# Macaron block on one core: another order at the start of the first feed-forward stage, and earlier LayerNorm moments in the attention

## The edit

At the start of the first feed-forward stage ScalarE rounds the first transposed input before it sums |w2|. The mean matmul of w2 moves from ahead of the first `h` block to ahead of the third, and VectorE reduces the sums of w2 after it has quantised all of w1. The four `is_lt` operations on w2 go from GpSimd to VectorE, and GpSimd's first residual addition no longer comes behind them. In the first chunk ScalarE makes all eight `g_hi` copies and VectorE none. In the attention the statistics and moments of batches 2 and 3 are taken at the beginning of the first period, ahead of the rope of batch 0, where they stood in its second half.

```diff
--- before.py
+++ after.py
@@ -25,6 +25,7 @@
 GROUPS = HEADS // 4
 BY_ACT = (0, 2, 4)
 BY_DVE = (1, 3, 5, 6, 7)
+MORE_BY_ACT = FC - len(BY_ACT)
 LN_EPS = 1e-5
 QUANT_EPS = 1e-8
 MASKED = -1e30
@@ -241,11 +242,8 @@
                         pool.wait_ge(bias_in, 32)
                         pool.tensor_scalar(b2h[:], b2f[:], 0.5, None, ALU.mult).then_inc(b2_ready, 1)
 
-                        pool.wait_ge(s_thr, 4)
-                        for k in range(4):
-                            pool.tensor_scalar(tern[1][:, k * 512:(k + 1) * 512], raw[1][:, k * 512:(k + 1) * 512],
-                                               thr[:, 1, 1:2], None, ALU.is_lt).then_inc(s_low, 1)
                         pool.wait_ge(b2_ready, 1)
+                        pool.wait_ge(s_quant, 1)
 
                     def residual(c):
 
@@ -286,22 +284,26 @@
                                                            ALU.is_gt, ALU.subtract).then_inc(s_quant, 1)
                             if half == 0:
                                 split_xt(dve, 0)
-
-                                dve.wait_ge(s_fold2, 4)
-                                nc.vector.tensor_reduce(wtot[:, 1:2], wsum2[:], AX.X, ALU.add).then_inc(s_tot, 1)
+                        dve.wait_ge(s_fold2, 4)
+                        nc.vector.tensor_reduce(wtot[:, 1:2], wsum2[:], AX.X, ALU.add).then_inc(s_tot, 1)
                         threshold(1)
 
-                    def low_part(gc, f):
-                        if f in BY_ACT:
-                            dve.wait_ge(ghi_act, len(BY_ACT) * gc + BY_ACT.index(f) + 1)
+                    def low_part(gc, f, first):
+                        if first:
+                            dve.wait_ge(ghi_act, f + 1)
+                        elif f in BY_ACT:
+                            dve.wait_ge(ghi_act, len(BY_ACT) * gc + MORE_BY_ACT + BY_ACT.index(f) + 1)
                         else:
-                            dve.wait_ge(ghi_s, len(BY_DVE) * gc + BY_DVE.index(f) + 1)
+                            dve.wait_ge(ghi_s, len(BY_DVE) * (gc - 1) + BY_DVE.index(f) + 1)
                         nc.vector.tensor_tensor(g_lo[:, f, :], g[:, f, :], g_hi[:, f, :].bitcast(F32), ALU.subtract)\
                           .then_inc(glo_s, 1)
 
                     def ternary_w2(k):
 
                         piece = slice(k * 512, (k + 1) * 512)
+                        if k == 0:
+                            dve.wait_ge(s_thr, 4)
+                        nc.vector.tensor_scalar(tern[1][:, piece], raw[1][:, piece], thr[:, 1, 1:2], None, ALU.is_lt).then_inc(s_low, 1)
                         dve.wait_ge(s_low, k + 1)
                         nc.vector.scalar_tensor_tensor(tern[1][:, piece], raw[1][:, piece], thr[:, 1, 0:1],
                                                        tern[1][:, piece].bitcast(F32), ALU.is_gt, ALU.subtract)\
@@ -315,14 +317,16 @@
                                 dve.wait_ge(x_in, 16 * c + 32)
                             ln_stats(following)
                         for f in range(FC):
-                            if f in BY_DVE:
+                            if first and f < 2:
+                                ternary_w2(f)
+                            if f in BY_DVE and not first:
                                 dve.wait_ge(g_ready, 4 + FC * gc + f + 1)
                                 nc.vector.tensor_copy(g_hi[:, f, :], g[:, f, :]).then_inc(ghi_s, 1)
                             if f > 0:
-                                if first and f % 2 == 1:
-                                    ternary_w2(f // 2)
-                                low_part(gc, f - 1)
-                        low_part(gc, FC - 1)
+                                if first and f in (2, 3):
+                                    ternary_w2(f)
+                                low_part(gc, f - 1, first)
+                        low_part(gc, FC - 1, first)
                         if following is not None:
                             ln_apply(dve, following, n)
                         dve.wait_ge(xb_ready, gc + 1)
@@ -351,25 +355,31 @@
 
                     def chunk(c, more):
                         gc = c + base
+                        first = phase == 0 and isinstance(c, int) and c == 0
                         for f in range(FC):
                             act.wait_ge(h_ready, FC * gc + f + 1)
                             nc.scalar.activation(g[:, f, :], h_bank[f % 4][:], ACT.Gelu, bias=b1c[:, f:f + 1]).then_inc(g_ready, 1)
-                            if f - 1 in BY_ACT:
+                            if f - 1 in BY_ACT or (first and f > 0):
                                 act.wait_ge(g_ready, 4 + FC * gc + f)
                                 nc.scalar.copy(g_hi[:, f - 1, :], g[:, f - 1, :]).then_inc(ghi_act, 1)
+                        if first:
+                            act.wait_ge(g_ready, 4 + FC * gc + FC)
+                            nc.scalar.copy(g_hi[:, FC - 1, :], g[:, FC - 1, :]).then_inc(ghi_act, 1)
                         if more:
                             round_xt(act, c + norm + 1)
 
                     if phase == 0:
 
+                        round_xt(act, 0)
                         act.wait_ge(w2_in, 32)
                         for k in range(4):
                             nc.scalar.activation(g[:, k, :], raw[1][:, k * 512:(k + 1) * 512], ACT.Abs,
                                                  accum_out=wsum2[:, k:k + 1]).then_inc(s_fold2, 1)
-                        round_xt(act, 0)
                         act.wait_ge(bias_in, 32)
                         act.wait_ge(s_fold2, 4)
-                    with act.Fori(0, LAST) as c:
+                    if phase == 0:
+                        chunk(0, True)
+                    with act.Fori(1 - phase, LAST) as c:
                         chunk(c, True)
                     chunk(LAST, phase == 0)
                     if phase == 0:
@@ -379,6 +389,11 @@
 
                 @block.tensor
                 def _(pe):
+                    def mean_of(m):
+                        pe.wait_ge(s_tot, m + 1)
+                        nc.tensor.matmul(y_bank[m][:, 0:1], ones_mean[:], wtot[:, m:m + 1], start=True, stop=True)\
+                          .then_inc(s_mean, 1)
+
                     def chunk(c, more):
                         gc = c + base
                         n = c + norm
@@ -386,6 +401,8 @@
                         pe.wait_ge(xt_hi_s, KC * n + KC)
                         pe.wait_ge(xt_lo_s, KC * n + KC)
                         for f in range(FC):
+                            if f == 2 and first:
+                                mean_of(1)
                             if f == FC // 2 and first:
 
                                 pe.wait_ge(s_quant, 2)
@@ -419,12 +436,8 @@
 
                     if phase == 0:
                         pe.wait_ge(const_ready, 15)
-                        for m in range(2):
-                            pe.wait_ge(s_tot, m + 1)
-                            nc.tensor.matmul(y_bank[m][:, 0:1], ones_mean[:], wtot[:, m:m + 1], start=True, stop=True)\
-                              .then_inc(s_mean, 1)
-                            if m == 0:
-                                transpose_x(pe, 0)
+                        mean_of(0)
+                        transpose_x(pe, 0)
 
                         pe.wait_ge(s_quant, 1)
                         chunk(0, True)
@@ -602,8 +615,16 @@
                 pool.wait_ge(mid_s, 2 * b + t + 1)
                 pool.tensor_tensor(parts[par][:, t, 2, :], rest[:, t, :], parts[par][:, t, 1, :], ALU.subtract).then_inc(low_s, 1)
 
+            def normals(p):
+                pair = p.turn(5)
+                pool.wait_ge(stat_s, CT * pair)
+                normaliser(pool, mom_s, rstd_s, pair - 1, CT)
+
             def step(p, h):
+                opening = p.known and p.p == FIRST
                 if h == 0:
+                    if opening:
+                        normals(p)
                     if p.has(1):
                         pad(p)
                         split_max(p, 0)
@@ -619,10 +640,8 @@
                     if p.has(3):
                         low(p, 0)
                         low(p, 1)
-                    if p.par == 1 and p.has(5, 2, BATCH - 2):
-                        pair = p.turn(5)
-                        pool.wait_ge(stat_s, CT * pair)
-                        normaliser(pool, mom_s, rstd_s, pair - 1, CT)
+                    if p.par == 1 and p.has(5, 2, BATCH - 2) and not opening:
+                        normals(p)
 
             pool.memset(m_parts[:], 0.0).then_inc(zeroed, 1)
             pool.memset(zero[:], 0.0).then_inc(zeroed, 1)
@@ -703,9 +722,12 @@
                                         res[:, bass.ts(b, QT), :], ALU.add).then_inc(wo_done, 1)
 
             def step(p, h):
+                opening = p.known and p.p == FIRST
                 if p.has(1):
                     maxima(p, h)
                 if h == 0:
+                    if opening:
```

(1 more changed line is left out.)

## The computation

```python
def _bit_quant(w):
    scale = jnp.maximum(jnp.mean(jnp.abs(w)), EPS)
    w_ternary = jnp.clip(jnp.round(w / scale), -1.0, 1.0)
    return w + jax.lax.stop_gradient(w_ternary - w)
...
w1q = _bit_quant(w1)                      # 1024 x 256
w2q = _bit_quant(w2)                      # 256 x 1024
h = jax.nn.gelu(jnp.einsum('bsd,fd->bsf', x, w1q) + b1, approximate=False)
return jnp.einsum('bsf,df->bsd', h, w2q) + b2
...
x = x + 0.5 * _L0_ffn_ref(_layernorm(x), w1, b1, w2, b2)
x = x + _L0_attn_ref(_layernorm(x), Wq, Wk, Wv, Wo)   # RoPE, causal softmax, 16 heads of 16
x = x + 0.5 * _L0_ffn_ref(_layernorm(x), w1, b1, w2, b2)
```

## Baseline

| | before |
|---|---|
| median of three runs | 651.38 us (648.69 to 651.41) |
| profiled execution, its own time | 651.7 us |
| its span | 649.7 us |
| TensorE (PE) busy over the span | 601.7 us (93%) |
| PE busy in the stretch 27 to 36 us, granted clock | 6.22 of 9.00 us, 0.81 |
| PE busy in the stretch 50 to 150 us, granted clock | 98.59 of 100.00 us, 1.00 |
| PE busy in the stretch 165 to 180 us, granted clock | 7.86 of 15.00 us, 0.77 |
| first matmul of `h` | starts at 17.28 us; from 19.14 to 20.84 us four of them, one block |
| ScalarE sums of w2 (four pieces) | 12.37 to 14.93 us |
| VectorE idle between the two stages | 156.79 to 159.34 us |

### Profiler output for the unedited kernel

One profiled execution on the slowest core, in us unless ns is written; L12 is line 12 of the kernel. 1 busy time (PEld: TensorE's weight loads), 2 busy tenths in 40 slices (PEclk: granted clock), 3 DMA queues, 4 the chain that ended last, 5 costly groups with the idle time before them and its releaser, 6 DMA issues. The chain is left out here.

```text
span 649.7 us, 17478 instructions
## 1 busy us (share of the span) xinstructions
PE 601.7 (93%) x6340; PEld 503.8 (78%) x6340; DVE 454.9 (70%) x914; ACT 334.5 (51%) x589; POOL 253.0 (39%) x447
## 2 busy tenths in 40 slices
PE   1899999998679999999999999999998799999997
PEld 1688888887457787887878788788675588888886
DVE  5967777776477776776767767677663377777764
ACT  2434444443215666655666557665656344444442
POOL 5843334441545443344433434333212233333330
PEclk9979999999889999999999999999999899999999
DMA  8420000000585665456554565555610000000001
GB/s 277 143 66 1 0 0 0 0 1 6 157 236 148 171 176 166 129 150 192 151 152 136 147 195 148 149 144 151 195 53 3 1 32 32 32 32 32 32 32 33
DMA packets 71139, 63.41 MB, mean 98 GB/s; under 512 B 4130, under 2 KB 64322, under 8 KB 71106
## 3 DMA queue, kind: packets, MB, share of 16 engines
q1 hardware_dynamic: 69922, 62.81, 33.4%
q10 hardware_dynamic: 1184, 0.14, 0.2%
HBM read 33.03 MB, written 29.36 MB: 96 GB/s over the span
## 5 line engine op out<-in xcount | busy, mean ns | idle before, releaser
L650 DVE TENSOR_REDUCE mx<-bank 128x2 f32<-128x512 f32 (+1 forms) x192 | 124.1, 688 | 39.7 <-PE bank L820 39.6
L399 PE MATMUL bank<-w2q,g_hi 128*128 128x256 f32 x512 | 125.7, 286 | 3.1 <-DVE g_lo L299 2.8
L356 ACT ACTIVATE g<-bank,b1c 128x512 f32<-128x512 f32 x128 | 88.3, 690 | 70.3 <-PE bank L394 66.9
L399 PE MATMUL bank<-w2q,g_lo 128*128 128x256 f32 x512 | 123.8, 283 | 0.0
L749 ACT ACTIVATE probs<-bank 128x512 f32<-128x512 f32 x192 | 111.9, 597 | 16.6 <-PE bank L820 9.2
L399 PEld LDWEIGHTS bank<-w2q,g_hi 128*128 128x128 f32 x512 | 97.7, 191 | 4.8 <-DVE w2q L306 1.9
L399 PEld LDWEIGHTS bank<-w2q,g_lo 128*128 128x128 f32 x512 | 97.8, 191 | 0.7
L299 DVE TENSOR_TENSOR g_lo<-g,g_hi 128x512 fp32r<-128x512 f32 x128 | 86.1, 704 | 3.5
L394 PE MATMUL bank<-xt_hi,w1q 128*128 128x512 f32 x256 | 81.7, 401 | 1.5 <-PEq L504 1.5
L394 PE MATMUL bank<-xt_lo,w1q 128*128 128x512 f32 x256 | 81.4, 399 | 0.0
L820 PE MATMUL bank<-k,q 99*64 99x128 bf16 (+1 forms) x1024 | 74.7, 246 | 0.0
(11 more groups left out here) (98 smaller groups left out, 1018.4 us busy)
## 6 DMA issues: line engine op xcount, KB each, us to landing
qk_slots<-parts SPq DMA_DIRECT2D x32, 384.0 KB, 3.5
q<-qk_slots SPq DMA_DIRECT2D x32, 384.0 KB, 4.0
k<-qk_slots SPq DMA_DIRECT2D x32, 384.0 KB, 4.8
qk_slots<-parts SPq DMA_DIRECT2D x32, 256.0 KB, 3.0
res<-x SPq DMA_DIRECT2D x8, 512.0 KB, 3.6
qk_slots<-parts SPq DMA_DIRECT2D x32, 128.0 KB, 3.2
out<-res SPq DMA_DIRECT2D x8, 512.0 KB, 2.9
w1f<-w1t SPq DMA_DIRECT2D x2, 512.0 KB, 6.5
```

The costliest lines, as they stand in the source:

```text
L356: nc.scalar.activation(g[:, f, :], h_bank[f % 4][:], ACT.Gelu, bias=b1c[:, f:f + 1]).then_inc(g_ready, 1)
L399: last = nc.tensor.matmul(y_bank[t % 2][:, 0:D], part[:, f, t * P:(t + 1) * P], w2q[:, f, :], start=f == 0 and part is g_hi, stop=f == FC ...
L650: nc.vector.tensor_reduce(o, i, AX.X, ALU.max).then_inc(s_done, 1)
```

## A guess before measuring

TensorE bounds the steady feed-forward part, but in the first chunk it waits for VectorE. The last g_lo 2.4 us earlier plus 0 for the attention gave -2.4 us, 649.0 us, range 646.4 to 651.4 us.

## Measured

The edit hardly moved the run time (-0.47%).

The kernel with the change takes 647.40 us (median of 11 runs, 645.36 to 649.73) against 651.38 us before (11 runs, 648.69 to 653.13). The ratio is 0.9953 with a 95% interval of 0.9932 to 0.9973: about 3.1 us less (0.0047 x 651.38), between 1.8 and 4.4. The profiled execution after has a span of 644.1 us, before 649.7 us. That difference of 5.6 us is larger than either, so it has to be cut into stages before it is believed.

A forecast was written before the change was run, and what follows sets the result against it.

The forecast's parts named there:

- undisturbed rows of 0.64 us a `g_lo`: First chunk, VectorE after the thresholds: eight g_lo of 0.64 us each, within 11.3 us of work mostly without waits.
- The step that failed: First chunk: GpSimd's 7.04 us held back the ternary pieces; the change removes it, adding four VectorE is_lt of 0.4 us each.
- The sum of VectorE's queue: First chunk: 11.3 us of VectorE work from the thresholds on; last g_lo ends near 32 us, 2.4 us earlier.
- The thresholds: First chunk: they come at about 20.5 us instead of 18.9, the mean of w2 being behind two blocks of 1.7 us.
- The clock, a missing term: Counted only in the slower case: TensorE's longer idle stretch ahead of the scores costs 1.5 us at the lower clock.
- the normalisation of batch 2: Attention: it no longer waits for the moments, taking up to 5.6 us out of VectorE's and TensorE's path.
- 0: Attention half's gain: batch 0's scores wait for keys by DMA, a chain that hardly moves; TensorE just waits longer there.

## Looking back

### Why the prediction came close, and what it missed

The forecast was 649.0 us, 2.4 us less, all of it from the first chunk of the first stage. Measured are 647.4 us, by the ratio 3.1 us less (1.8 to 4.4). The place was right and the size near. The reason given for it was wrong in its main part, and two terms were missing. That the total came out near is partly luck: the two traces have 3.2 us for VectorE's queue and 1.7 us for TensorE's clock, less 0.6 us in the attention, 4.3 us in all, where the forecast had 2.4 us for the queue and nothing for the other two. The 3.1 us of the repeated runs lie between the two sums.

**The main cause.** Before, GpSimd added the bias to the residual of the first chunk (128x1024) just when VectorE formed `g_lo`, and one `g_lo` then took 2.88 us instead of 0.68. That put off the end of the chunk, and TensorE, waiting for `g_lo`, fell to the slow clock. The order of the change brings that addition forward, from 26.1 to 14.6 us. The kernel before with only this moved took 647.5 us, 0.9958 of before (0.9943 to 0.9973), about 2.7 us less. The changed kernel with only this put back took 651.6 us, 1.0016 of before (1.0001 to 1.0032). The prediction named neither the addition nor the 3.48 us that two `g_lo` took in the timeline before. It came near the measured end because it summed the new queue from undisturbed rows of 0.64 us a `g_lo`, and so took the blocked one out without noticing it.

**The step that failed:** that GpSimd's 7.04 us of `is_lt` on w2 held the ternary pieces back, and that taking them over was part of the gain. With the `is_lt` put back on GpSimd alone, VectorE waited for it 0.39 and 0.37 us, and the kernel kept its gain (0.9945 of before, 0.9928 to 0.9962). Taking them over costs VectorE four times 0.5 us, which is about what it saves: those two waits, and three ternary operations of 1.17 to 1.18 us instead of 0.75 beside GpSimd.

**The sum of VectorE's queue.** Forecast was 2.4 us earlier, measured 3.2 us (last `g_lo` at 31.13 instead of 34.36 us). By the distances of the starts in the two traces: 2.2 us for the blocked `g_lo`, 2.4 us for the five casts that ScalarE took (0.7 of it because two of them ran beside GpSimd's `is_lt`), 1.5 us for a wait for the second GELU ahead of the first cast, 0.4 us for a ternary operation that took 1.17 instead of 0.75 us beside GpSimd, less 2.1 us for the four `is_lt` and 1.2 us for the later mean: 3.2 us. The thresholds came at 20.2 us, forecast 20.5. With the five casts put back alone the last `g_lo` ended 1.9 us later in the trace, so VectorE's queue and not ScalarE is the limit there; ScalarE's last copy in the changed kernel ended at 28.4 us. The repeated runs don't show these 1.9 us: that kernel took 0.9957 of before (0.9940 to 0.9973), the whole change 0.9953. What the casts are worth in the kernel's time stays open.

**The clock, a missing term.** Before the change TensorE was busy for only 1.35 of the 3 us from 29 us, and then its clock was at 0.50 from about 32.5 to 39.4 us; after, it was busy for 2.99 us there and the clock stays at 1.00. From the last `g_lo` to the end of the chunk this is worth 1.7 us in the two traces, and up to the attention 1.5 us in the kernel with only the residual moved. The Trainium skill, "TensorE: Matmul & The Clock Gate", Part 1, describes two states, 1.2 and 2.4 GHz, set by how busy the array has been lately; the granted clock of 0.50 and 1.00 in the stretches from 29 to 41 us agrees. The profile before had a clock of 0.81 from 27 to 36 us, and the prediction counted the clock only as something to lose, not to win.

**The attention.** That the normalisation of batch 2 would lose its wait of 5.6 us and the scores still not begin sooner was right: TensorE waits 8.59 us for the keys instead of 1.00 us. But "0" was a little too good. The attention half alone took 1.0024 of before (1.0008 to 1.0040), 1.6 us more. In the traces the scores begin 23.1 us (whole change) and 23.6 us (this half alone) after the block begins, 22.4 us before; the rest of the 1.6 us isn't settled. Moments ahead of the rope delay the store of batch 0 by 0.4 us, and from the issue of its first keys to the scores it takes 5.64 us instead of 5.37, now that the stores of batch 1 follow at once; that they are the reason is argued, not shown. With the whole change the ratio contains this loss already: the feed-forward half alone took 646.4 us, 0.9946 of before (0.9926 to 0.9967).

**What hid the size.** The two profiled spans differ by 5.6 us. 1.3 us of that arose in the second feed-forward stage, where the clock dropped in one execution (0.66 from 510 to 515 us) and not in the other with the same work; the repeated runs, which spread by 4 us for one kernel, don't show it as a gain.

### What to carry to other kernels

- Before you sum a queue, look for the operation that is longer than its like. Two of the same kind in 3.48 us where others take 1.28 us are a reason to look at what another engine does at the same time; moving that other operation may be worth more than taking work off the queue.
- A wait of TensorE can cost twice: its own length, and the slow clock after it (1.7 us in the first chunk here). A change that shortens the waits should be credited with both. Whether the slow clock costs anything must be looked up in what follows: after the long wait of 8.6 us for the keys the clock was 0.50 for 8 us more, and yet the stretch from the scores to the normalisation of batch 4 was no longer than before (23.06 and 23.19 us).
- Work done earlier helps only up to the next thing that didn't move. Here that was the store and load of the keys, and putting the moments ahead of them made just that chain 0.7 us longer.

### What the runs showed of the hardware

A VectorE operation on two tensors in on-chip memory (SBUF) was held up by nearly the whole of a GpSimd operation. Before the change: GpSimd's addition 26.12 to 29.06 us; one `g_lo` that started at the same time took its usual 0.68 us, the next started at 26.7 us and ended 0.6 us after the addition, nearly its usual 0.68 us, as if almost all of its work was done then. With the addition put back in the changed kernel, it was 2.86 us again. GpSimd's side waited too: its addition took 2.94 and 2.74 us there, and 2.36 us where it ran beside other work. The Trainium skill, "SBUF — State Buffer", § SBUF: two separate sides, calls the port pair that both engines share "an exclusive lock, not a bandwidth split": whoever starts first keeps it for the whole instruction, where the VectorE operation has two inputs in SBUF and GpSimd's reads SBUF. For the addition the durations agree: GpSimd's addition is longer by 0.6 and 0.4 us, most of one `g_lo`, and the next `g_lo` is longer by the rest of the addition. The lock itself isn't seen in any trace.

GpSimd's `is_lt` (128x512, one tensor read) did far less. By that rule it too would hold up a `g_lo` until it ends, and here the measured times decide: beside it a cast took 0.71 to 0.83 us instead of 0.42, a ternary operation 1.17 instead of 0.75 us, and two `g_lo` together their usual 1.28 us. Why it holds up less than the addition isn't settled here.
